# Self-attention with keys and queries split once per group, keys spread into diagonal blocks by DMA, and the maximum taken as the bias of the exponential

## The chip, the cores and the metric

The kernel runs on one core of a Trainium2 chip. TensorE (PE) multiplies matrices into PSUM, VectorE (DVE), ScalarE (ACT) and GpSimd (POOL) work on SBUF and PSUM, SyncE (SP) issues transfers. Each engine takes its instructions in order and waits on semaphores. The metric is device time in microseconds, the median of several executions.

## The reference

The program is one layer of a perceiver: cross-attention of 16 batches of 128 tokens (512 wide) to a context, then self-attention of these tokens, then a mixture of experts. The change is in the self-attention:

```python
def _L0_attn_ref(x, Wq, Wk, Wv):
    b, s, d = x.shape                 # 16, 128, 512; N_HEADS = 16, HEAD_DIM = 32
    def proj(W):
        return (x @ W.T).reshape(b, s, N_HEADS, HEAD_DIM).transpose(0, 2, 1, 3)
    q, k, v = (proj(Wq), proj(Wk), proj(Wv))
    scores = jnp.einsum('bhqd,bhkd->bhqk', q, k) / jnp.sqrt(jnp.float32(d))
    attn = jax.nn.softmax(scores, axis=-1)
    out = jnp.einsum('bhqk,bhkd->bhqd', attn, v)
    return out.transpose(0, 2, 1, 3).reshape(b, s, d)
```

x is the layer norm of the tokens; the result is added to the tokens, which are normed a second time and go to a gate, a shared feed-forward part and the experts.

## The kernel before

The program has three parts in a row: the cross-attention, `self_attention_and_routing`, and the experts. The second takes the 16 batches in four groups of G = 4. `product` (L81 to L83) makes an fp32 product of three matmuls in the format fp32r: high by high, low by high, high by low. So each operand is needed as a high part (a ScalarE copy that rounds) and a low part (raw less high, on VectorE or POOL).

In a group, TensorE projects queries and keys of all four batches: eight blocks of 128 features (`project_qk`), each four times three matmuls of 512 columns into one of the four banks of S (`sa_scores`). ScalarE copies each bank to `qkT` (`project_out`). Then values are projected for a batch at a time (`project_v`).

A head has 32 features, so four heads share a block of 128 partitions. For one matmul to give the scores of four heads apart, the keys of a batch are written into diagonal blocks: partitions 32r to 32r+31 hold head r's keys in columns 128r to 128r+127, and the rest is zero (`k_block`; the buffers are those of `hT_hi`, `hT_lo`, which the feed-forward part uses later, so POOL zeroes them in every group). Per batch, `score_operands_high` makes four copies of 32x512 and one of the queries on ScalarE, `k_low` two of the low blocks on POOL, `score_operands_low` the other two and the queries' on VectorE. There is one such buffer, so a batch's operands are written after the scores of the batch before.

`score` is 4 quads of heads by three matmuls. VectorE takes the maximum of a quad (`maximum`, 128 queries x 4 heads x 128 keys) and writes scores less maximum to `probs` (`shift`). ScalarE takes the exponential of a quad in place (`attend`), which also multiplies by 512^-0.5. TensorE transposes 16 blocks (`turn_probs`), ScalarE copies them to `probsT` (`probsT_out`), TensorE multiplies head by head with the values and a column of ones (`mix`, 128x33 for each of 16 heads). VectorE divides by the sum that the column gives and adds to the tokens (`mix_out`), and norms them (`norm`: statistics, a reciprocal root by POOL, the scaling); TensorE transposes the result (`turn_normed`), ScalarE and VectorE split it (`normed_high`, `normed_low`), SyncE stores it.

The order on each engine is written by hand in its `step`. TensorE: eight projections, two of values, the first batch's scores, two of values, the second's scores, then transposes and mix of the first; after that for each batch the next one's scores, its own transposes, its own mix and the normed tokens of the batch before.

Of the kernel before, what the change touches and what calls it, by code (L numbers as in the profile page):

```python
# [805 lines left out]
def self_attention_and_routing(nc, x1_in, W_qkT, W_vT, W_g, W_s13, W_s2, ident_in, before_in, normed_out, acc_out,  # L806
# [4 lines left out]
    V_ORDER = [(n + G - 1) % G for n in range(G)]  # L811
    VW = HD + 1
    with ExitStack() as stack:
        m = Memory(nc, stack, "sa")
        wqk = [m.sb("wqk_hi", [P, KD, 2 * D], F32R), m.sb("wqk_lo", [P, KD, 2 * D], F32R)]
# [10 lines left out]
        xn = m.sb("xn", [P, 4, D])  # L826
# [6 lines left out]
        qkT = m.sb("qkT", [P, CQ, G * P])  # L833
# [3 lines left out]
        head_max = m.sb("head_max", [P, H])  # L837
        head_inv = m.sb("head_inv", [P, H])
        mixed = m.sb("mixed", [P, D])
        gate = m.sb("gate", [P, G * P])  # L840
        hT = m.sb("hT", [P, G * P])
        hT_hi = m.sb("hT_hi", [P, CF, G * P], F32R)
        hT_lo = m.sb("hT_lo", [P, CF, G * P], F32R)
        acc = m.sb("acc", [P, 2, D])

        logitsT = m.sb("logitsT", [E, G * P])
# [9 lines left out]
        one_hot = m.sb("one_hot", [P, G, TOPK, E])  # L856
# [3 lines left out]
        ranked = m.sb("ranked", [P, G, TOPK, E])  # L860
# [15 lines left out]
        q_hi, q_lo = xnT_hi[:, :, (G - 1) * P:G * P], xnT_lo[:, :, (G - 1) * P:G * P]  # L876
        k_hi, k_lo = hT_hi, hT_lo
# [21 lines left out]
        qk_read = m.tally("qk_read", CQ)  # L899
# [3 lines left out]
        scored = m.tally("scored", 4 * G, 1)  # L903
        k_zeroed = m.tally("k_zeroed", 2)
        qk_hi_done = m.tally("qk_hi_done", 5 * G)
        k_lo_done = m.tally("k_lo_done", 2 * G)
        qk_lo_done = m.tally("qk_lo_done", 3 * G)
        max_done = m.tally("max_done", 4 * G)
        shift_done = m.tally("shift_done", 4 * G)
# [32 lines left out]
        def k_block(t, r):  # L942

            return t[r * HD:(r + 1) * HD, :, r * P:(r + 1) * P]

        def k_raw(j, r):
            return qkT[r * HD:(r + 1) * HD, CQ // 2:CQ, j * P:(j + 1) * P]
# [10 lines left out]
        def _(sp):  # L958
# [19 lines left out]

            def step(g, more):
                for j in range(G):  # L980
                    if more and j == G - 1:
                        sp.wait_ge(probs_turned.sem, probs_turned.value(g, 4 * G))
                        sp.dma_start(x_next, x1_in[bass.ds(g * G + G, G)].rearrange("b p d -> p b d")).then_inc(x_landed.sem, 16)
                    sp.wait_ge(norm_steps.sem, norm_steps.value(g, 3 * (G + j) + 3))
                    sp.dma_start(normed_out[bass.ds((g * G + j) * P, P), :], xn[:, 2 + j % 2, :]).then_inc(normed_stored[j % 2].sem, 16)
# [12 lines left out]
        def _(pool):  # L998
# [4 lines left out]
            nc.gpsimd.memset(counted[:], 0.0)  # L1003
            for j in range(G):
# [20 lines left out]
            def zero_k(g):  # L1025
# [1108 lines left out]
```

## Time and profile before

| | us |
|---|---|
| median of three runs | 1770.86 |
| the three runs | 1767.09 to 1771.77 |
| the profiled execution | 1776.24 |
| its span, first to last instruction | 1774.4 |
| TensorE busy | 1553.0 |
| start of the second group's first projection | 849.81 |
| start of the third group's first projection | 996.76 |

The span is what lies between the first and the last instruction of the profiled execution; its own time is a little longer. A granted clock of 1.00 is TensorE's full 2.4 GHz, 0.5 is 1.2 GHz, and a value between is a stretch that had both. In a table of windows each engine has its busy time in the window and its instructions in brackets. In a timeline, what stands in square brackets is how long the engine was idle before an instruction, and what released it.

### The profile page before, as it was taken

What the parts mean: (1) busy time and instruction counts of PE and PEld (TensorE: products, weight loads), DVE (VectorE), ACT (ScalarE), POOL (GpSimd) and SP (SyncE); (2) the same over time, 40 slices, a digit from 0 to 9 for tenths busy, and PEclk for the clock granted to TensorE, in tenths of its full rate; (3) what the DMA queues carried; (4) which work ended last, traced back from release to release, by engine and by line L of the source; (5) the groups of instructions that cost most, each with busy time, mean ns of one, the idle gap of its engine ahead of it and who ended that gap; (6) DMA issues with size and microseconds to landing.
All of it is one profiled execution on the core that took longest, in us unless ns stands there. A gap on an engine that the chain in (4) does not pass through costs nothing. (4 is left out here: it accounts for less than half of the span.)

```text
span 1774.4 us, 25544 instructions
## 1 busy us (share of the span) xinstructions
PE 1553.0 (88%) x7228; PEld 1240.6 (70%) x7228; DVE 1150.6 (65%) x1731; ACT 933.9 (53%) x1462; POOL 526.7 (30%) x454
## 2 busy tenths in 40 slices
PE   4899999999999994979988987997859999999765
PEld 3677777777777773766776776776748787777544
DVE  5788888788778854654374284455347777676655
ACT  5676776777777742531351252243126666666544
POOL 0111221111122102110510420241326666666443
PEclk8899999999999996968978987996979999999887
DMA  7776666766666635010000001000069999999876
GB/s 244 247 233 227 210 228 224 244 233 228 225 225 208 228 115 203 4 48 7 19 12 35 25 6 42 24 1 25 13 242 265 252 271 263 265 263 246 253 225 205
DMA packets 83335, 289.80 MB, mean 163 GB/s; under 512 B 14833, under 2 KB 15858, under 8 KB 76114
## 3 DMA queue, kind: packets, MB, share of 16 engines
q1 hardware_dynamic: 63282, 246.67, 40.5%
q0 software_dynamic: 20000, 42.55, 11.4%
q8 instruction: 18, 0.29, 0.1%
q14 instruction: 35, 0.29, 0.1%
HBM read 254.77 MB, written 34.41 MB: 163 GB/s over the span
## 5 line engine op out<-in xcount | busy, mean ns | idle before, releaser
L506 DVE TENSOR_TENSOR xa_ctx_lo<-xa_raw,xa_ctx_hi 128x1024 fp32r<-128x1024 f32 x256 | 338.7, 1349 | 59.5 <-ACT xa_ctx_hi L358 58.8
L358 ACT ACTIVATE xa_ctx_hi<-xa_raw 128x1024 fp32r<-128x1024 f32 x256 | 265.8, 1059 | 137.8 <-DMA xa_raw<-ctx_cols 62.2
L1923 DVE TENSOR_TENSOR ex_w_lo<-ex_w_raw,ex_w_hi 128x1024 fp32r<-128x1024 f32 (+1 forms) x96 | 169.8, 1771 | 83.3 <-ACT ex_w_hi L1794 82.0
L81 PE MATMUL ex_up<-ex_w_hi,ex_xT_hi 128*128 128x512 f32 x320 | 140.2, 438 | 40.0 <-DVE ex_w_lo L1923 37.5
L1743 POOL DMA_INDIRECT out<-ex_y,ex_near_pair x64 | 138.7, 2167 | 110.9 <-ACT ex_y L1828 52.1
L1794 ACT ACTIVATE ex_w_hi<-ex_w_raw 128x1024 fp32r<-128x1024 f32 (+1 forms) x96 | 143.2, 1496 | 43.7 <-DMA ex_w_raw<-W_expert 43.6
L308 POOL TENSOR_TENSOR xa_var_eps<-xa_mean_var,xa_eps_pow 128x1 f32<-128x1 f32 x16 | 3.0, 189 | 469.9 <-DVE xa_mean_var L525 469.9
L83 PE MATMUL ex_up<-ex_w_hi,ex_xT_lo 128*128 128x512 f32 x320 | 132.1, 413 | 0.0
L82 PE MATMUL ex_up<-ex_w_lo,ex_xT_hi 128*128 128x512 f32 x320 | 131.9, 412 | 0.0
L81 PE MATMUL xa_scores<-xa_ctx_hi,xa_cw_hi 128*128 128x512 f32 x256 | 103.2, 403 | 6.8 <-DVE xa_cw_lo L506 6.8
L81 PE MATMUL xa_summed<-xa_ctx_hi,xa_probsT_hi 128*128 128x512 f32 x256 | 106.9, 417 | 0.3
L81 PEld LDWEIGHTS ex_up<-ex_w_hi,ex_xT_hi 128*128 128x128 f32 x320 | 64.1, 200 | 55.2 <-issue 43.3
L82 PE MATMUL xa_scores<-xa_ctx_lo,xa_cw_hi 128*128 128x512 f32 x256 | 101.4, 396 | 0.0
L83 PE MATMUL xa_scores<-xa_ctx_hi,xa_cw_lo 128*128 128x512 f32 x256 | 100.9, 394 | 0.0
L83 PE MATMUL xa_summed<-xa_ctx_hi,xa_probsT_lo 128*128 128x512 f32 x256 | 100.8, 394 | 0.0
L82 PE MATMUL xa_summed<-xa_ctx_lo,xa_probsT_hi 128*128 128x512 f32 x256 | 100.8, 394 | 0.0
L1194 DVE TENSOR_TENSOR sa_hT_lo<-sa_qkT,sa_hT_hi 32x512 fp32r<-32x512 f32 x32 | 34.8, 1088 | 91.0 <-ACT sa_hT_hi L1075 90.4
L1923 DVE TENSOR_TENSOR ex_xT_lo<-ex_turn,ex_xT_hi 128x512 fp32r<-128x512 f32 x81 | 55.6, 687 | 56.6 <-ACT ex_xT_hi L1794 56.4
L1020 POOL TENSOR_TENSOR sa_var_eps<-sa_mean_var,sa_eps_pow 128x1 f32<-128x1 f32 x32 | 6.1, 190 | 277.0 <-DVE sa_mean_var L1206 277.0
L1482 PE MATMUL sa_work<-sa_v,sa_probsT 128*128 128x33 f32 x512 | 70.5, 302 | 12.2 <-ACT sa_probsT L1075 12.2
L1482 PEld LDWEIGHTS sa_work<-sa_v,sa_probsT 128*128 128x128 f32 x512 | 68.5, 219 | 16.4 <-issue 12.5
L1740 POOL DMA_INDIRECT ex_xg<-normed_rows,ex_near_pair x64 | 72.1, 1126 | 21.2 <-issue 19.2
(268 smaller groups left out, 4033.9 us busy)
## 6 DMA issues: line engine op xcount, KB each, us to landing
ex_w_raw<-W_expert SPq DMA_DIRECT2D x50, 1536.0 KB, 9.2
xa_raw<-ctx_cols SPq DMA_DIRECT2D x128, 512.0 KB, 4.6
xa_raw<-ctx_rows SPq DMA_DIRECT2D x128, 512.0 KB, 4.6
out<-sa_acc SPq DMA_DIRECT2D x18, 256.0 KB, 2.0
xa_x_in<-x SPq DMA_DIRECT2D x16, 256.0 KB, 5.4
xa_raw<-W_lT SPq DMA_DIRECT2D x8, 512.0 KB, 4.6
x_rows<-xa_x SPq DMA_DIRECT2D x16, 256.0 KB, 5.1
normed_rows<-sa_xn SPq DMA_DIRECT2D x16, 256.0 KB, 2.0
```

The costliest lines, as they stand in the source:

```text
L81: nc.tensor.matmul(out, sh, mh, start=first, stop=False)
L82: nc.tensor.matmul(out, sh, ml, start=False, stop=False)
L83: return nc.tensor.matmul(out, sl, mh, start=False, stop=last)
L358: return nc.scalar.activation(out, src, ACT.Copy)
L506: return V.tensor_tensor(out, raw, hi.bitcast(F32), ALU.subtract)
L1020: nc.gpsimd.tensor_tensor(var_eps[:], mean_var[:, 1:2], eps_pow[:, 0:1], ALU.add).then_inc(rstd_steps.sem, 1)
L1194: return V.tensor_tensor(out, raw, hi.bitcast(F32), ALU.subtract)
L1482: last = nc.tensor.matmul(work[h // 8][:, (h % 8) * VW:(h % 8 + 1) * VW], probsT[:, h, :], v[:, j, h, :], start=True, stop=True)
L1740: pool.indirect_dma_start(xg[:, u, :], None, normed, bass.IndirectOffsetOnAxis(ap=pairs, axis=0)).then_inc(gathered[u], 16)
L1743: pool.indirect_dma_start(out, bass.IndirectOffsetOnAxis(ap=pairs, axis=0), y[:, u, :], None, compute_op=ALU.add).then_inc(added, 16)
L1794: return nc.scalar.activation(out, src, ACT.Copy)
L1923: return V.tensor_tensor(out, raw, hi.bitcast(F32), ALU.subtract)
```

## The change

Keys are projected first and split once for the whole group, out of PSUM: `keys_high` on ScalarE (128x512, four times) and `keys_low` on VectorE. They lie in buffers that share memory with tensors of other stages. Then values are projected for all four batches, then queries into the four other banks, and the queries are split out of PSUM as well, multiplied by 512^-0.5 in the split: the first batch's 128 columns in one piece, the other 384 in another.

The diagonal blocks are written by SyncE's transfers from SBUF to SBUF, eight a batch (four blocks, high and low), each 32 partitions x 4 x 128 values, 64 KB. There are two pairs of buffers: a new one, zeroed once at the start by POOL, and `hT_hi`, `hT_lo`, zeroed per group as before. The first two batches' blocks are written when the keys are split; the third's when the first's scores are done; the fourth's, in SyncE's order, behind the store of the first batch's normed tokens and after the second's scores.

The maximum is negated and goes as a bias into the exponential, which reads PSUM; a bias is one value a partition, so a quad is four exponentials of 128x128 in place of one of 128x512, and no shift is left. POOL's `k_low` is gone.

The order in a turn of the loop goes by quarters: the next batch's scores are put quad by quad between transposes and mixes of this batch, and `norm` is taken apart into `moments` and `normed`, with one maximum in between.

```diff
@@ -808,10 +808,23 @@
+        with nc.sbuf_tensor("sa_k_hi", [P, KD, G * P], F32R) as k_hi, nc.sbuf_tensor("sa_k_lo", [P, KD, G * P], F32R) as k_lo, \
+                nc.sbuf_tensor("sa_q0_hi", [P, KD, P], F32R) as q0_hi, nc.sbuf_tensor("sa_q0_lo", [P, KD, P], F32R) as q0_lo:
+            pass
...
+        spread = [[m.sb("spread_hi", [P, CF, 4 * P], F32R), m.sb("spread_lo", [P, CF, 4 * P], F32R)], [hT_hi, hT_lo]]
...
+            def spread_keys(g, j):
+                if j < 2:
+                    sp.wait_ge(k_hi_done.sem, k_hi_done.value(g, KD))
+                    if j:
+                        sp.wait_ge(k_zeroed.sem, k_zeroed.value(g, 2))
+                else:
+                    sp.wait_ge(scored.sem, scored.value(g, 4 * (j - 1)))
+                for part, k in enumerate((k_hi, k_lo)):
+                    if j == 0 and part:
+                        sp.wait_ge(k_lo_done.sem, k_lo_done.value(g, KD))
+                    for r in range(4):
+                        rows = slice(r * HD, (r + 1) * HD)
+                        sp.dma_start(spread[j % 2][part][rows, :, r * P:(r + 1) * P].bitcast(F32), k[rows, :, j * P:(j + 1) * P].bitcast(F32))\
+                            .then_inc(k_spread[j % 2].sem, 16)
+
             def step(g, more):
+                spread_keys(g, 0)
+                spread_keys(g, 1)
                 for j in range(G):
+                    if j + 2 < G:
+                        spread_keys(g, j + 2)
...
+            for t in spread[0]:
+                nc.gpsimd.memset(t[:].bitcast(F32), 0.0)
...
+            def first_queries_high(g, c):
+                act.wait_ge(qk_done.sem, qk_done.value(g, KD + c + 1))
+                nc.scalar.activation(q0_hi[:, c, :], q_out(c)[:, 0:P], ACT.Copy, scale=SCALE).then_inc(q0_hi_done.sem, 1)
+
+            def queries_high(g, c):
+                act.wait_ge(qk_done.sem, qk_done.value(g, CQ))
+
+                act.wait_ge(q0_lo_done.sem, q0_lo_done.value(g, c + 1))
+                nc.scalar.activation(q_hi[:, c, P:G * P], q_out(c)[:, P:G * P], ACT.Copy, scale=SCALE).then_inc(q_hi_done.sem, 1)
...
+            def exps(g, j, c):
+                if j == 0 and c == 0:
+                    act.wait_ge(x_moved.sem, x_moved.value(g, 0))
+                act.wait_ge(max_done.sem, max_done.value(g, 4 * j + c + 1))
+                act.wait_ge(probs_turned.sem, probs_turned.value(g, 4 * (j - 1) + c + 1))
                 for r in range(4):
-                    copy(k_block(k_hi, r), k_raw(j, r)).then_inc(qk_hi_done.sem, 1)
-                if j == 0:
-                    act.wait_ge(v_done.sem, v_done.value(g, 1))
-                copy(q_hi, qkT[:, 0:CQ // 2, j * P:(j + 1) * P]).then_inc(qk_hi_done.sem, 1)
-
-            def attend(g, j):
-                for c in range(4):
-                    act.wait_ge(shift_done.sem, shift_done.value(g, 4 * j + c + 1))
-                    four = probs[:, 4 * c:4 * c + 4, :]
-                    nc.scalar.activation(four, four, ACT.Exp, scale=float(D) ** -0.5).then_inc(exp_done.sem, 1)
-
-            def probsT_out(g, j):
-                for q in range(4):
-                    act.wait_ge(probs_turned.sem, probs_turned.value(g, 4 * j + q + 1))
-                    act.wait_ge(mixed_done.sem, mixed_done.value(g, j))
-                    copy(probsT[:, q * 4:q * 4 + 4, :], turn[q % 2][:].rearrange("p (h t) -> p h t", h=4)).then_inc(probsT_read.sem, 1)
+                    h = 4 * c + r
+                    last = nc.scalar.activation(probs[:, h, :], S[:, c, r * P:(r + 1) * P], ACT.Exp, bias=neg_max[:, h:h + 1])
+                last.then_inc(exp_done.sem, 1)
...
-                for c in range(CQ):
-                    project_out(g, c)
-                score_operands_high(g, 0)
-                score_operands_high(g, 1)
-                attend(g, 0)
+                for c in range(KD):
+                    keys_high(g, c)
                 act.wait_ge(w_lo, NW + 1)
+                first_queries_high(g, 0)
+                first_queries_high(g, 1)
+                exps(g, 0, 0)
+                first_queries_high(g, 2)
+                exps(g, 0, 1)
+                first_queries_high(g, 3)
+                for c in range(KD):
+                    queries_high(g, c)
+                exps(g, 0, 2)
+                exps(g, 0, 3)
                 for j in range(G):
-                    probsT_out(g, j)
-                    if j + 2 < G:
-                        score_operands_high(g, j + 2)
+                    probsT_out(g, j, 0)
+                    probsT_out(g, j, 1)
                     if j + 1 < G:
-                        attend(g, j + 1)
+                        exps(g, j + 1, 0)
+                    probsT_out(g, j, 2)
+                    if j + 1 < G:
+                        exps(g, j + 1, 1)
+                    probsT_out(g, j, 3)
+                    if j + 1 < G:
+                        exps(g, j + 1, 2)
                     if j:
                         normed_high(g, G + j - 1)
+                    if j + 1 < G:
+                        exps(g, j + 1, 3)
...
-                maximum(0)
-                for c in range(4):
-                    if c < 3:
-                        maximum(c + 1)
-                    shift(c)
...
+            def maximum(g, j, c):
+                dve.wait_ge(scored.sem, scored.value(g, 4 * j + c + 1))
+                V.tensor_reduce(neg_max[:, 4 * c:4 * c + 4], S[:, c, :].rearrange("p (r n) -> p r n", n=P), AX.X, ALU.max,
+                                negate=True).then_inc(max_done.sem, 1)
...
+                for j in range(G):
+                    if j:
+                        mix_out(g, j - 1)
+                        moments(g, G + j - 1)
                     if j + 1 < G:
-                        maximum_and_shift(g, j + 1)
-                    if j + 2 < G:
-                        score_operands_low(g, j + 2)
-                    mix_out(g, j)
+                        maximum(g, j + 1, 0)
+                    if j:
+                        normed(g, G + j - 1)
                     if j + 1 < G:
+                        for c in range(1, 4):
+                            maximum(g, j + 1, c)
+                    if j:
                         normed_low(g, G + j - 1)
-                    norm(g, G + j)
-                normed_low(g, 2 * G - 2)
+                mix_out(g, G - 1)
+                norm(g, 2 * G - 1)
...
-                for c in range(CQ):
-                    project_qk(g, c)
+                for c in range(KD):
+                    project_k(g, c)
                 pe.wait_ge(w_lo, 4)
-                project_v(g, 0)
-                project_v(g, 1)
-                score(g, 0)
-                project_v(g, 2)
-                project_v(g, 3)
-                score(g, 1)
-                turn_probs(g, 0)
-                mix(g, 0)
-                for j in range(1, G):
+                for n in range(G):
+                    project_v(g, n)
+                project_q(g, 0)
+                project_q(g, 1)
+                score(g, 0, 0)
+                project_q(g, 2)
+                score(g, 0, 1)
+                project_q(g, 3)
+                score(g, 0, 2)
+                score(g, 0, 3)
+                for j in range(G):
+                    turn_probs(g, j, 0)
+                    turn_probs(g, j, 1)
                     if j + 1 < G:
-                        score(g, j + 1)
-                    turn_probs(g, j)
-                    mix(g, j)
-                    turn_normed(g, G + j - 1)
+                        score(g, j + 1, 0)
+                    mix(g, j, 0)
+                    if j + 1 < G:
+                        score(g, j + 1, 1)
+                    turn_probs(g, j, 2)
+                    mix(g, j, 1)
+                    if j + 1 < G:
+                        score(g, j + 1, 2)
+                    turn_probs(g, j, 3)
+                    if j + 1 < G:
+                        score(g, j + 1, 3)
+                    if j:
+                        turn_normed(g, G + j - 1)
+                    mix(g, j, 2)
+                    mix(g, j, 3)
```

TensorE, in the last of the four groups, at the border between one batch's scores and the next one's, before: `sa_hT_hi`, `sa_hT_lo` are the diagonal blocks, `sa_xnT` here the queries, `sa_work` the mix, `sa_xn` the normed tokens.

```order
L81 MATMUL sa_scores<-sa_hT_hi,sa_xnT_hi 128x512
L82 MATMUL sa_scores<-sa_hT_lo,sa_xnT_hi 128x512
L83 MATMUL sa_scores<-sa_hT_hi,sa_xnT_lo 128x512
L1474 MATMUL sa_turn<-sa_ident,sa_probs 128x128 x16
L1482 MATMUL sa_work<-sa_v,sa_probsT 128x33 x16
L1429 MATMUL sa_turn<-sa_ident,sa_xn 128x128 x4
L81 MATMUL sa_scores<-sa_hT_hi,sa_xnT_hi 128x512
L82 MATMUL sa_scores<-sa_hT_lo,sa_xnT_hi 128x512
L83 MATMUL sa_scores<-sa_hT_hi,sa_xnT_lo 128x512
```

And after, the second half of the second batch's turn in the same group, with the third batch's scores: `sa_spread` are the new diagonal blocks, `sa_xn_second` the normed tokens.

```order
L1522 MATMUL sa_turn<-sa_ident,sa_probs 128x128 x4
L1533 MATMUL sa_work<-sa_v,sa_probsT 128x33 x4
L81 MATMUL sa_scores<-sa_spread_hi,sa_xnT_hi 128x512
L82 MATMUL sa_scores<-sa_spread_lo,sa_xnT_hi 128x512
L83 MATMUL sa_scores<-sa_spread_hi,sa_xnT_lo 128x512
L1522 MATMUL sa_turn<-sa_ident,sa_probs 128x128 x4
L81 MATMUL sa_scores<-sa_spread_hi,sa_xnT_hi 128x512
L82 MATMUL sa_scores<-sa_spread_lo,sa_xnT_hi 128x512
L83 MATMUL sa_scores<-sa_spread_hi,sa_xnT_lo 128x512
L1468 MATMUL sa_turn<-sa_ident,sa_xn_second 128x128 x4
L1533 MATMUL sa_work<-sa_v,sa_probsT 128x33 x8
L1522 MATMUL sa_turn<-sa_ident,sa_probs 128x128 x8
```

The twelve score matmuls that stood together now stand in threes, between mixes of four heads and transposes in fours; the last eight heads of a mix stay together, and the next batch's transposes follow them.

ScalarE in the same group, the exponentials and copies between two mixes, before: `sa_probsT` are copies of transposed probabilities, `sa_hT_hi` and `sa_xnT_hi` the high parts of keys and queries.

```order
L1110 ACTIVATE sa_probs<-sa_probs 128x512 x4
L1075 ACTIVATE sa_probsT<-sa_turn 128x512 x4
L1075 ACTIVATE sa_hT_hi<-sa_qkT 32x4x128 x4
L1075 ACTIVATE sa_xnT_hi<-sa_qkT 128x4x128
L1110 ACTIVATE sa_probs<-sa_probs 128x512 x4
```

And after, one turn of the loop: `sa_xnT_hi` is now the high part of the normed tokens.

```order
L1088 ACTIVATE sa_probsT<-sa_turn 128x512 x2
L1127 ACTIVATE sa_probs<-sa_scores,sa_neg_max 128x128 x4
L1088 ACTIVATE sa_probsT<-sa_turn 128x512
L1127 ACTIVATE sa_probs<-sa_scores,sa_neg_max 128x128 x4
L1088 ACTIVATE sa_probsT<-sa_turn 128x512
L1127 ACTIVATE sa_probs<-sa_scores,sa_neg_max 128x128 x4
L1088 ACTIVATE sa_xnT_hi<-sa_turn 128x4x128
L1127 ACTIVATE sa_probs<-sa_scores,sa_neg_max 128x128 x4
```

The copies of keys and queries are gone from the loop, and each quad's exponentials (four in place of one) stand behind one copy of transposed probabilities.

## Rows read from the trace of the kernel before

**Rows 1.** Busy time of the engines over the span, from the page.
```profile
PE 1553.0 (88%) x7228; PEld 1240.6 (70%) x7228; DVE 1150.6 (65%) x1731; ACT 933.9 (53%) x1462; POOL 526.7 (30%) x454
```

**Rows 2.** Windows of the second self-attention group, by stretch.
```profile
core 0: us, PE busy (x) PEld busy (x) DVE busy (x) ACT busy (x) POOL busy (x), PEclk, DMA share, GB/s
849.81:872.21 22.40, 22.40 (x97) 17.99 (x96) 0.69 (x1) 4.82 (x8) 17.65 (x17) 1.00 0.05 13
849.81:891.24 41.43, 39.62 (x170) 31.31 (x169) 15.01 (x21) 13.80 (x23) 24.97 (x22) 1.00 0.03 7
891.24:942.60 51.36, 40.47 (x230) 34.99 (x228) 33.99 (x67) 23.32 (x41) 8.46 (x12) 0.73 0.10 36
942.60:996.76 54.16, 48.58 (x208) 36.83 (x209) 26.43 (x70) 10.35 (x19) 2.95 (x8) 0.88 0.05 20
```

**Rows 3.** Windows inside the loop of that group, same columns.
```profile
891.24:894.50 3.26, 2.18 (x17) 1.64 (x15) 2.56 (x5) 2.32 (x5) 0.00 (x0) 1.00 0.00 0
894.50:899.40 4.90, 4.35 (x32) 4.22 (x32) 4.27 (x6) 4.80 (x9) 2.74 (x2) 0.81 0.00 0
899.40:904.50 5.10, 5.08 (x12) 4.03 (x13) 3.55 (x10) 0.15 (x1) 0.76 (x2) 0.51 0.00 0
928.20:932.60 4.40, 3.66 (x16) 3.00 (x16) 1.17 (x3) 2.39 (x4) 0.74 (x2) 0.61 0.15 60
```

**Rows 4.** Timeline of TensorE in that group: start, duration, work, idle before, releaser.
```profile
888.39 0.50 PE L81 MATMUL sa_scores<-sa_hT_hi,sa_xnT_hi 128*128 128x512 f32 x1 [0.18 <-DVE sa_xnT_lo L1194]
...
891.24 1.04 PE L1474 MATMUL sa_turn<-sa_ident,sa_probs 128*128 128x128 f32 x8
...
894.57 4.35 PE L1482 MATMUL sa_work<-sa_v,sa_probsT 128*128 128x33 f32 x32 [0.86 <-ACT sa_probsT L1075]
...
928.27 3.66 PE L1474 MATMUL sa_turn<-sa_ident,sa_probs 128*128 128x128 f32 x16 [2.12 <-DVE sa_xnT_lo L1194]
...
937.37 1.09 PE L1429 MATMUL sa_turn<-sa_ident,sa_xn 128*128 128x128 f32 x4
...
942.60 1.12 PE L1429 MATMUL sa_turn<-sa_ident,sa_xn 128*128 128x128 f32 x4 [4.14 <-DVE sa_xn L1211]
```

**Rows 5.** Timeline of VectorE and ScalarE in that loop, same columns.
```profile
925.28 0.21 DVE L1255 RECIPROCAL sa_head_inv<-sa_work 128x8 f32<-128x8 f32 x1 [2.70 <-PE sa_work L1482]
...
928.75 0.18 DVE L1206 BATCH_NORM_AGGREGATE sa_mean_var<-sa_stats 128x2 f32<-128x6 f32 x1
...
910.72 2.17 ACT L1110 ACTIVATE sa_probs<-sa_probs 128x512 f32<-128x512 f32 x4
```

**Rows 6.** Lines by form, that group: count, busy, mean ns, idle before.
```profile
L1232 DVE TENSOR_TENSOR sa_probs<-sa_scores,sa_head_max 128x512 f32<-128x512 f32 x16 | 10.6, 683 | 1.2 <-PE sa_turn L1474 1.2
...
L1194 DVE TENSOR_TENSOR sa_hT_lo<-sa_qkT,sa_hT_hi 32x512 fp32r<-32x512 f32 x8 | 8.0, 994 | 25.7 <-ACT sa_hT_hi L1075 25.6
...
L1075 ACT ACTIVATE sa_qkT<-sa_scores 128x512 f32<-128x512 f32 x8 | 4.8, 597 | 16.8 <-PE sa_scores L83 16.8
...
L1110 ACT ACTIVATE sa_probs<-sa_probs 128x512 f32<-128x512 f32 x16 | 9.0, 619 | 1.1 <-DVE sa_probs L1232 1.1
...
L1172 ACT ACTIVATE sa_shifted<-sa_shifted 128x128 f32<-128x128 f32 x1 | 0.3, 310 | 2.9 <-DVE sa_top_shifted L1301 2.9
```

**Rows 7.** Tile xa_probs of the cross-attention: exponentials with a bias (min/median/max ns).
```profile
L375 ACT ACTIVATE xa_probs<-xa_scores,xa_neg_max x64: 676/687/696, 35.6 to 640.3; 128x512 f32<-128x512 f32 x64
```

**Rows 8.** DMA issues: SyncE's at the start, and KB and us to landing.
```profile
0.80 0.88 SPq L230 DMA_DIRECT2D xa_x_in<-x  x2
...
ex_ident<-ident SPq DMA_DIRECT2D x1, 64.0 KB, 2.0
...
sa_ident<-ident SPq DMA_DIRECT2D x1, 64.0 KB, 4.9
```

**Rows 9.** Start of the self-attention: a memset and a store of SyncE.
```profile
676.71 1.80 POOL L1029 MEMSET sa_hT_lo<- 128x2048 f32 x1
...
674.85 0.40 SPq L965 DMA_DIRECT2D pair_of_slot<-sa_empty_near  x1
```

More of the change, by code:

```diff
@@ L810, in self_attention_and_routing @@
     CF = 512 // P
-    V_ORDER = [(n + G - 1) % G for n in range(G)]
     VW = HD + 1
@@ L940, in self_attention_and_routing, with q_out @@
         x_next = stage[0].rearrange("p (j d) -> p j d", j=G)
[L942 to L947, printed above, removed]
+        def q_out(c):
+            return (turn + work)[c][:]
         def flat(ap):
@@ L1428, in turn_normed @@
                 for k in range(KD):
-                    last = nc.tensor.transpose(turn[n % 2][:, k * P:(k + 1) * P], xn[:, 2 * (n // G) + j % 2, k * P:(k + 1) * P], ident[:])
+                    last = nc.tensor.transpose(turn[n % 2][:, k * P:(k + 1) * P], (xn_second if n >= G else xn_first)[:, j % 2, k * P:(k + 1) * P], ident[:])
                 last.then_inc(turned.sem, 1)
@@ L1468, in turn_probs @@
-            def turn_probs(g, j):
-                pe.wait_ge(xnT_lo_done.sem, xnT_lo_done.value(g, G if j == 0 else G + max(0, j - 1)))
-                for q in range(4):
-                    pe.wait_ge(exp_done.sem, exp_done.value(g, 4 * j + q + 1))
-                    pe.wait_ge(probsT_read.sem, probsT_read.value(g, 4 * j + q - 1))
-                    for t in range(4):
-                        last = nc.tensor.transpose(turn[q % 2][:, t * P:(t + 1) * P], probs[:, 4 * q + t, :], ident[:])
-                    last.then_inc(probs_turned.sem, 1)
@@ L1477, in mix, with score @@
-            def mix(g, j):
-                pe.wait_ge(probsT_read.sem, probsT_read.value(g, 4 * j + 4))
-                pe.wait_ge(v_read.sem, v_read.value(g, G))
-                pe.wait_ge(mix_steps.sem, mix_steps.value(g, 6 * j))
-                for h in range(H):
+                from_tokens(work[n % 2][:], n, (xnT_hi, xnT_lo), wv, KD).then_inc(v_done.sem, 1)
+            def score(g, j, c):
+                pe.wait_ge(k_spread[j % 2].sem, k_spread[j % 2].value(g, 16 * 8 * (j // 2 + 1)))
+                if j == 0:
+                    pe.wait_ge(k_lo_done.sem, k_lo_done.value(g, c + 1))
+                    pe.wait_ge(q0_lo_done.sem, q0_lo_done.value(g, c + 1))
+                    q = q0_hi[:, c, :], q0_lo[:, c, :]
+                else:
+                    pe.wait_ge(exp_done.sem, exp_done.value(g, 4 * (j - 1) + c + 1))
+                    pe.wait_ge(q_lo_done.sem, q_lo_done.value(g, KD))
+                    q = q_hi[:, c, tokens_of(j)], q_lo[:, c, tokens_of(j)]
+                product(nc, S[:, c, :], q, (spread[j % 2][0][:, c, :], spread[j % 2][1][:, c, :]), True, True).then_inc(scored.sem, 1)
@@ new lines, in turn_probs @@
+            def turn_probs(g, j, q):
+                if q == 0:
+                    pe.wait_ge(xnT_lo_done.sem, xnT_lo_done.value(g, G if j == 0 else G + max(0, j - 1)))
+                if j == 0 and q < 2:
+                    pe.wait_ge(q_lo_done.sem, q_lo_done.value(g, q + 1))
+                pe.wait_ge(exp_done.sem, exp_done.value(g, 4 * j + q + 1))
+                pe.wait_ge(probsT_read.sem, probsT_read.value(g, 4 * j + q - 1))
+                for t in range(4):
+                    last = nc.tensor.transpose(turn[q % 2][:, t * P:(t + 1) * P], probs[:, 4 * q + t, :], ident[:])
+                last.then_inc(probs_turned.sem, 1)
@@ L1482, in mix @@
+            def mix(g, j, q):
+                pe.wait_ge(probsT_read.sem, probsT_read.value(g, 4 * j + q + 1))
+                if j == 0:
+                    pe.wait_ge(v_read.sem, v_read.value(g, G))
+                    pe.wait_ge(q_lo_done.sem, q_lo_done.value(g, 3 + q // 2))
+                else:
+                    pe.wait_ge(mix_steps.sem, mix_steps.value(g, 6 * (j - 1) + 2 + 3 * (q // 2)))
+                for h in range(4 * q, 4 * q + 4):
                     last = nc.tensor.matmul(work[h // 8][:, (h % 8) * VW:(h % 8 + 1) * VW], probsT[:, h, :], v[:, j, h, :], start=True, stop=True)
-                last.then_inc(mixed_done.sem, 1)
+                if q == 3:
+                    last.then_inc(mixed_done.sem, 1)
```

172 lines of the change are left out of this document (79 added, 93 removed).

## The prediction

> **What bounds the kernel now.** I read the page's busy shares first, then a table of windows over one of the four groups, then each engine's order of time inside the group's loop. TensorE is busy 88% of the span [rows 1], but the share mixes stages. The changed stage is the four passes of the self-attention group; I work with the second, whose start and the next one's bound the windows of [rows 2], and take the others to be like it. It has three stretches: projections and first scores, 41.43 us at full clock with TensorE busy 39.62; the loop of transposes, mixes and scores, 51.36 us, busy 40.47, clock 0.73; gate and feed-forward, 54.16 us, untouched. So the first stretch is bound by TensorE's own work, and the loop by two things. One is the clock: inside the loop it is 1.00 in the transposes behind a score (891.24 to 894.50), 0.81 while the mix runs alone (894.50 to 899.40), 0.51 through the scores after it, and recovers [rows 3]. The other is the relay: the timeline shows TensorE waiting for a ScalarE copy before a mix, 2.12 before the last transposes and 4.14 before the last turn [rows 4], while VectorE's 32-row splits spent 25.7 us idle behind ScalarE's [rows 6].
>
> **The change part by part, per group.**
>
> *Engines off the end.* VectorE loses 16 shifts (10.6) and eight 32-row splits (8.0) [rows 6] and gets twelve short splits, estimated at 6. ScalarE loses eight copies of the projection (4.8) and 20 operand copies and gets 12 short ones. Both had idle time, so this is worth only what lies on the chain below. VectorE was gapless in the loop's first half, so half of its loss counts, through the chain.
>
> *First stretch.* TensorE now does twelve projections and one batch's scores and nothing waits for the operands' splits in between. Eight projections take 22.40 [rows 2], 2.80 each, twelve 33.6; a score 2.85 (888.39 to 891.24 [rows 4]); 0.3 for a wait at the first quad: 36.8 against 41.43, **gain 4.6**. What goes is the second score of the stretch (moved into the loop) and its waits.
>
> *Exponentials.* Sixteen of 128x512 become 64 of 128x128 with a bias, from PSUM. No row has that. The nearest: 128x128 without bias 0.31 [rows 6]; a bias and an accumulator at 128x512 take 0.687 [rows 7] against 0.597 of a plain PSUM copy [rows 6], so +0.09: 0.40 alone. In a row four 128x512 with mean 0.619 [rows 6] took 2.17 [rows 5], 0.10 overlap each: 0.30 from start to start, **1.2 for a quad**. Bounds: 0.91 (the short row, overlapped) and 2.4 (each as long as a long one).
>
> *Loop.* New chain of one turn (batches 1 and 2): mix_out and moments 3.05 (925.28 to 928.93 less a low pass of 0.6 in between [rows 5]), the next maximum 0.6, exps of a quad 1.2, a copy of transposed probabilities 0.6, exps 1.2, copy 0.6, exps 1.2, high and low of the normed tokens 0.6 and 0.7: 9.7. TensorE's own work in a turn at full clock: scores 2.85, 16 transposes 2.1 (8 in 1.04 [rows 4]), mix 3.5 (4.35 x 0.81 [rows 3, 4]), turn_normed 0.5: 9.0. The chain is longer, so a turn is 9.7. The first has no mix_out, but two quads of exps stand ahead of its first copies on ScalarE: 2.4, then four copies 2.4, two quads 2.4, a score's quarter 0.7, half a mix 1.75, and 1.1 for hand-overs, 10.8. The last has no scores: 7.2 to the mix's end and the old tail, 937.37 to 942.60 [rows 4], 5.2: 12.4. Sum 42.6 against 51.36: **gain 8.8**. Hand-overs in the middle turns are not counted; the exps' bounds are wider.
>
> *Clock.* The 42.6 is at full clock, and the loop before had 0.73. The new order breaks the mixes into fours of heads between scores and transposes, but the last two fours of each batch stay together. I keep a part: one batch's scores at the low level (1.2 GHz) (5.10 [rows 3] less 2.85, 2.25), half a mix (1.75) and 1.5 for transposes: **loss 5.5**. Bounds: nothing, and everything low. For the latter, doubling TensorE's work: scores 5.1, transposes 4.2, mix 7.0, turn 1.1, so turns of 16.3, 17.4, 17.4 and 12.3 + 5.2: 68.6, 26.0 more than at 2.4 GHz. 5.5 is 21% of it; before, a clock of 0.73 is about half of the time at the low level. The last batch's transposes, alone on TensorE from 928.20 to 932.60, have a mean of 0.61 [rows 3], above the low level's 0.5: there the clock rose with nothing else to raise it.
> The Trainium skill ("TensorE: Matmul & The Clock Gate", Part 4: PE-mode transpose) says that transposes don't engage the full clock, since they don't count as busy in the same way. By that the loop, with more transposes between the scores, would run low: the price is that of the second rival below. The trace disagrees: the clock rose within a stretch of transposes alone.
>
> *Spreading the keys by DMA.* Per batch SyncE issues eight transfers of 64 KB, SBUF to SBUF, in place of engine copies. Issue: two in 0.88 [rows 8], so 0.44 each, 3.5 for eight; landing between 2.0 and 4.9 after issue, which 64 KB rows show [rows 8]. So 5.5 to 8.4 a batch. Cover: the keys are split after four projections (849.81 + 11.2, and a copy: 861.5), and batches 0 and 1 are issued from there, landed by 870 and 874. They are needed six projections later (877.8) and at the first turn's third step (36.8 + 1.1: 887.7). Batch 2 waits for the first batch's scores (886.6) and is needed one turn later, 898.5: 12 of room for 8.4. Batch 3 stands on SyncE behind the store of the normed tokens, which waits for VectorE's mix_out, moments and maximum some 4.5 into the second turn, and is needed 10.8 after that turn's start: room 6 for 5.5 to 8.4. I charge 0, bound 2 a group. If the cover of batches 0 and 1 were gone, all of the 5.5 to 8.4 would stand before the first score.
>
> *Once.* Two POOL memsets of 128x2048, 1.80 each [rows 9], now precede the setup on which SyncE's first stores and the weight loads behind them wait (674.85 [rows 9]). Charge **3.0**, bounds 0 (hidden behind the loads of x) and 3.6.
>
> **Sum.** Per group 4.6 + 8.8 - 5.5 = 7.9, four groups 31.6, less 3.0: 28.6. The profiled execution took 1776.24 (span 1774.4, 1.8 around it): 1747.6. It lies 5.4 above the median 1770.86, so I give 1742.
>
> **The rivals.**
> 1. *Full clock throughout.* For it: the transposes behind a score kept 1.00 [rows 3]. Against: every mix of before let it fall. Four times 13.4 less 3.0 is 50.6: 1720.
> 2. *The interleaved loop stays at 1.2 GHz* (the other side). Mechanism: pieces of mix between short scores never hold what a whole batch's scores held; the place is the four turns. Against: scores did raise the clock, and so did transposes [rows 3]. Price: loop 68.6 against 51.36, +17.2, front -4.6, so +12.6 a group, four +50.4, +3.0: 1824. It decides from the point where 12.65 (4.6 + 8.8 - 0.75) of the 26.0 is paid, 49%.
> 3. *The eight transfers run one after another.* If each took 2.0, 32 of them from 861.5 end at 925.5, and the last batch's scores want theirs at 908.2: 17.3 late, in which the clock's 5.5 are hidden. 17.3 - 13.4 = 3.9 a group, and 3.0: 18.6, so 1789. It decides from 1.85 us a transfer. Against: issues stand 0.44 apart, and the engines' share of DMA in the loop is 0.10 [rows 2].
> The Trainium skill ("DMA: Bandwidth & Descriptors", Rules for kernel authors) has it that transfers under 64 KB pay mostly overhead and should be put together. These stand at that size. The trace agrees on the overhead (2.0 for 64 KB [rows 8]) and shows no queue of such transfers.
> 4. *The relay takes it back:* exps at 0.52 each (2.1 a quad, +0.9 on nine quads of the chain) pay 8 a group, all of the net gain: 1771 to 1774. For it: each hand-over crosses three engines. Against: the 0.31 row.
>
> **How the numbers follow.** Forecast 0.60, full clock 0.15, low clock 0.08, serial transfers 0.07, relay 0.10. Less than 0.3% (5.3 us; the three runs before span that) can't be told from no change. Faster 0.77 (the first two and a little of the relay), same 0.08, slower 0.15. The forecast's own range, 1728 to 1760: down by the exps' floor (0.3 x 9 x 4 = 11) and the memsets (3); up by a clock loss of 9 instead of 5.5 (14) and 1 us of late transfers a group (4). Two in ten left out: low clock and serial transfers above, full range 1716 to 1770, which takes in full clock and most of the relay.
>
> **What would show it.** First stretch of a group near 36.8 from its first projection to its first transpose of probabilities; loop 48, its clock from 0.8 to 0.95; exps at 0.30 from start to start; TensorE's idle time in the loop put down to ScalarE's copies and VectorE's normed tokens; no score waiting for a DMA; first projection some 3 later. Wrong if the loop's clock is below 0.75, if a score waits for a spread transfer, or if exps stand over 0.4 apart.

## The result, and the profile after

The changed kernel takes 1761.64 us (median of 11 runs) against 1775.52 in 11 runs of the kernel before: a ratio of 0.9921 (95% interval 0.9900 to 0.9941), 13.9 us faster where 28.6 were forecast. The time lies 1.6 above the forecast's own range (1728 to 1760) and inside its full range (1716 to 1770); the gain is a little under half of the forecast one.

The profiled execution took 1773.39, the slowest of its runs, and is only 2.85 shorter than that of before. So the stages are compared, not the totals. First the windows of the second group, which answer to [rows 2]: its three stretches, and then the four turns of its loop.

```profile
core 0: us, PE busy (x) PEld busy (x) DVE busy (x) ACT busy (x) POOL busy (x), PEclk, DMA share, GB/s
848.12:884.90 36.78, 36.69 (x158) 29.01 (x156) 9.66 (x17) 7.73 (x21) 19.36 (x18) 1.00 0.14 36
884.90:937.58 52.68, 42.04 (x242) 37.01 (x241) 26.05 (x56) 25.73 (x76) 2.98 (x8) 0.76 0.18 55
937.58:991.49 53.91, 48.45 (x209) 36.88 (x209) 25.88 (x69) 10.36 (x19) 2.95 (x8) 0.88 0.05 19
884.90:900.17 15.27, 13.33 (x61) 11.56 (x61) 5.01 (x9) 8.90 (x29) 0.00 (x0) 0.66 0.13 34
900.17:910.15 9.98, 8.87 (x66) 7.83 (x66) 6.70 (x15) 6.85 (x21) 0.76 (x2) 1.00 0.19 57
910.15:925.19 15.04, 13.58 (x64) 11.93 (x65) 6.76 (x14) 7.04 (x22) 0.74 (x2) 0.66 0.10 32
925.19:937.58 12.39, 6.26 (x55) 5.68 (x53) 7.58 (x19) 2.95 (x6) 1.48 (x4) 0.82 0.32 106
```

The first stretch is what was forecast, 36.78. The loop is 1.3 longer than before instead of 3.3 shorter. The second and fourth turns match their full-clock sums (9.98 for 9.7, 12.39 for 12.4); the first and third take 15 at a mean clock of 0.66. The other groups are alike, but for the first group's first turn (13.74 at 0.75) and the last group's third (15.96 at 0.68). TensorE's timeline shows what it did ahead of them; columns as in [rows 4].

```profile
886.70 0.47 PE L81 MATMUL sa_scores<-sa_hT_hi,sa_xnT_hi 128*128 128x512 f32 x1 [0.71 <-DVE sa_xnT_lo L1267]
...
888.86 1.92 PE L1533 MATMUL sa_work<-sa_v,sa_probsT 128*128 128x33 f32 x8 [1.23 <-ACT sa_probsT L1088]
890.59 0.77 PE L81 MATMUL sa_scores<-sa_hT_hi,sa_xnT_hi 128*128 128x512 f32 x1
891.16 0.63 PE L82 MATMUL sa_scores<-sa_hT_lo,sa_xnT_hi 128*128 128x512 f32 x1
...
901.31 0.39 PE L82 MATMUL sa_scores<-sa_spread_lo,sa_xnT_hi 128*128 128x512 f32 x1
...
912.67 0.80 PE L81 MATMUL sa_scores<-sa_hT_hi,sa_xnT_hi 128*128 128x512 f32 x1 [1.46 <-DMA sa_hT_lo<-sa_k_lo]
913.27 0.63 PE L82 MATMUL sa_scores<-sa_hT_lo,sa_xnT_hi 128*128 128x512 f32 x1
...
937.58 1.11 PE L1468 MATMUL sa_turn<-sa_ident,sa_xn_second 128*128 128x128 f32 x4 [4.87 <-DVE sa_xn_second L1244]
```

In the first turn TensorE waits 0.71 for the queries' low parts and 1.23 for ScalarE's first copies; in the third 1.46 for the last batch's diagonal blocks. Behind the 1.23 and the 1.46 the matmuls of 512 columns stand at 0.63, where they take 0.39 in the second turn, at a clock of 1.00. The windows show that the clock fell within the first of these two waits and at the end of the second:

```profile
884.90:888.70 3.80, 2.02 (x12) 1.33 (x11) 2.94 (x6) 2.88 (x11) 0.00 (x0) 1.00 0.27 69
888.80:898.90 10.10, 10.04 (x38) 8.96 (x39) 2.05 (x3) 4.78 (x16) 0.00 (x0) 0.50 0.10 26
899.05:912.60 13.55, 11.05 (x84) 9.78 (x83) 8.98 (x21) 9.02 (x27) 0.76 (x2) 1.00 0.20 58
912.70:922.80 10.10, 10.10 (x36) 8.80 (x37) 2.99 (x6) 3.52 (x12) 0.74 (x2) 0.50 0.07 26
933.20:937.58 4.38, 0.00 (x1) 0.00 (x1) 3.02 (x8) 0.00 (x0) 0.74 (x2) 0.50 0.54 209
```

The last row is the end of the fourth turn, in which TensorE waits for VectorE: the low level costs nothing there. ScalarE's timeline says why the copies are late, and SyncE's why the blocks are.

```profile
885.66 1.14 ACT L1127 ACTIVATE sa_probs<-sa_scores,sa_neg_max 128x128 f32<-128x128 f32 x4 [0.54 <-DVE sa_neg_max L1259]
887.18 1.14 ACT L1127 ACTIVATE sa_probs<-sa_scores,sa_neg_max 128x128 f32<-128x128 f32 x4 [0.39 <-DVE sa_neg_max L1259]
888.20 1.10 ACT L1088 ACTIVATE sa_probsT<-sa_turn 128x512 f32<-128x512 f32 x2
```

```profile
905.58 0.36 SPq L1009 DMA_DIRECT2D normed_rows<-sa_xn_second  x1
906.07 2.54 SPq L996 DMA_DIRECT2D sa_hT_hi<-sa_k_hi  x4
908.65 2.52 SPq L996 DMA_DIRECT2D sa_hT_lo<-sa_k_lo  x4
```

Two quads of exponentials, each with a wait for its maximum, stand ahead of the copies. The last batch's eight transfers are issued behind the store at 905.58, 0.64 apart, and their data are there at 912.67.

The four groups are 6.3, 3.6, 3.4 and 0.1 shorter than before (143.77, 143.37, 143.36 and 151.09 against 150.06, 146.95, 146.76 and 151.21, from first projection to first projection, the last to the experts' first matmul): 13.4 together. From the first load of x to the first projection it is 29.89 (674.46 to 704.35) against 27.19: 2.7 lost. That makes 10.7, which the interval of the ratio (10.5 to 17.8) holds. The experts, whose code is untouched, took 485.6 of the span here and 479.7 before, and between 472.4 and 485.6 over all profiles of this study: so a single pair of profiles can't show the total.

### The profile page after: what moved, and what is told of

It reads as the page before. It is cut to its first block and busy times, and to the rows that moved or that the text cites. A ratio compares the mean times of both kernels' runs of the same rounds, so it can differ in the third digit from the quotient of the medians.

```text
span 1771.6 us, 25670 instructions
## 1 busy us (share of the span) xinstructions
PE 1554.1 (88%) x7228; PEld 1246.1 (70%) x7228; DVE 1092.5 (62%) x1667; ACT 919.2 (52%) x1590; POOL 485.2 (27%) x424
## 5 line engine op out<-in xcount | busy, mean ns | idle before, releaser
L1810 POOL DMA_INDIRECT out<-ex_y,ex_near_pair x64 | 135.0, 2109 | 113.0 <-ACT ex_y L1895 50.8
L83 PE MATMUL ex_up<-ex_w_hi,ex_xT_lo 128*128 128x512 f32 x320 | 133.5, 417 | 0.0
L1127 ACT ACTIVATE sa_probs<-sa_scores,sa_neg_max 128x128 f32<-128x128 f32 x256 | 73.4, 381 | 37.9 <-DVE sa_neg_max L1259 37.9
L1259 DVE TENSOR_REDUCE sa_neg_max<-sa_scores 128x4 f32<-128x512 f32 x64 | 43.7, 688 | 66.3 <-PE sa_scores L83 65.4
L1533 PEld LDWEIGHTS sa_work<-sa_v,sa_probsT 128*128 128x128 f32 x512 | 77.2, 231 | 10.5 <-ACT sa_probsT L1088 8.6
L1807 POOL DMA_INDIRECT ex_xg<-normed_rows,ex_near_pair x64 | 75.9, 1186 | 22.1 <-issue 18.9
```

The costliest lines, as they stand in the source:

```text
L83: return nc.tensor.matmul(out, sl, mh, start=False, stop=last)
L1127: last = nc.scalar.activation(probs[:, h, :], S[:, c, r * P:(r + 1) * P], ACT.Exp, bias=neg_max[:, h:h + 1])
L1259: V.tensor_reduce(neg_max[:, 4 * c:4 * c + 4], S[:, c, :].rearrange("p (r n) -> p r n", n=P), AX.X, ALU.max, negate=True).then_inc(max_don ...
L1533: last = nc.tensor.matmul(work[h // 8][:, (h % 8) * VW:(h % 8 + 1) * VW], probsT[:, h, :], v[:, j, h, :], start=True, stop=True)
L1807: pool.indirect_dma_start(xg[:, u, :], None, normed, bass.IndirectOffsetOnAxis(ap=pairs, axis=0)).then_inc(gathered[u], 16)
L1810: pool.indirect_dma_start(out, bass.IndirectOffsetOnAxis(ap=pairs, axis=0), y[:, u, :], None, compute_op=ALU.add).then_inc(added, 16)
```

## The experiments

Two theories stood at first. **W**: the clock falls behind TensorE's waits, so a wait costs itself and the turn behind it. **I**: it falls because scores and mixes are taken apart into quarters. Ratios are to the kernel before, run on the same chip. Windows of turns are those of the second group where nothing else is said.

**The last batch's blocks early.**

```diff
 def step(g, more):                      # SyncE
     spread_keys(g, 0)
     spread_keys(g, 1)
+    for j in range(2, G):
+        spread_keys(g, j)
     for j in range(G):
-        if j + 2 < G:
-            spread_keys(g, j + 2)
```

> SyncE issues the fourth batch's blocks as soon as the second batch's scores are done, ahead of the store of the first batch's normed tokens; nothing else changes. The third turn of the loop took 15.0 us in the changed kernel (forecast 9.7), of which 1.5 are a wait for these blocks. Theory W (the clock falls behind TensorE's waits): with the wait gone the third turn keeps 1.00 and falls to about 10, -5 a group, -20 in all: near 1742. Theory I (the clock falls because scores and mixes are taken apart into quarters, whatever the waits): only the wait goes, -1.5 a group, the turn's mean clock stays near 0.66: near 1756.

Measured: 1760.95, ratio 0.9902 (0.9870 to 0.9933), no change against the changed kernel. Its turns:

```profile
885.13:901.12 15.99, 14.04 (x61) 12.27 (x61) 5.02 (x9) 8.92 (x29) 0.00 (x0) 0.64 0.18 45
901.12:915.49 14.37, 14.37 (x65) 12.86 (x66) 6.84 (x14) 7.19 (x21) 0.76 (x2) 0.57 0.13 41
915.49:925.16 9.67, 8.89 (x66) 7.84 (x65) 6.68 (x15) 6.85 (x22) 0.75 (x2) 1.00 0.07 27
```

The third turn came back as W says, 9.67 at 1.00, but the second fell to 14.37 at 0.57, with TensorE busy all through it: no wait there to blame. The low level of the first turn went on into the second. The third and fourth groups do the same; in the first group the second turn kept 1.00 (9.93). W is right on the turn and wrong on the sum; I names the sum and misses both turns.

**The copies first.**

```diff
-    exps(g, 0, 2)                       # ScalarE
-    exps(g, 0, 3)
     for j in range(G):
         probsT_out(g, j, 0)
         probsT_out(g, j, 1)
+        if j == 0:
+            exps(g, 0, 2)
+            exps(g, 0, 3)
```

> In the first turn ScalarE takes the first two copies of transposed probabilities ahead of the last two quads of exponentials; nothing else changes. The first turn took 15.3 us, with waits of 0.7 and 1.2 in front of its first score and first mix. Theory W: the 1.2 goes and the clock holds, first turn about 10.5, -4.8 a group: near 1743. Theory I: the 1.2 goes, the clock stays near 0.66 in that turn: near 1757.

Measured: 1742.24, ratio 0.9798 (0.9770 to 0.9826). The first turn is 9.0 to 9.1 at 1.00 in all four groups. Here are its first three turns in the second group, and the third turn of the third group.

```profile
887.68:896.72 9.04, 8.33 (x62) 7.49 (x61) 5.01 (x9) 8.17 (x28) 0.00 (x0) 1.00 0.22 58
896.72:906.67 9.95, 8.89 (x67) 7.84 (x66) 6.68 (x15) 7.27 (x23) 0.76 (x2) 1.00 0.19 57
906.67:917.35 10.68, 9.13 (x65) 7.86 (x65) 6.88 (x15) 7.01 (x22) 0.74 (x2) 1.00 0.14 45
1039.30:1054.29 14.99, 13.47 (x65) 11.80 (x65) 6.79 (x14) 6.99 (x22) 0.74 (x2) 0.66 0.10 32
```

Theory W holds for the first turn. The third is less simple; in the two groups its wait for the blocks is the same to the hundredth:

```profile
909.22 0.50 PE L81 MATMUL sa_scores<-sa_hT_hi,sa_xnT_hi 128*128 128x512 f32 x1 [1.49 <-DMA sa_hT_lo<-sa_k_lo]
...
1041.85 0.79 PE L81 MATMUL sa_scores<-sa_hT_hi,sa_xnT_hi 128*128 128x512 f32 x1 [1.49 <-DMA sa_hT_lo<-sa_k_lo]
```

One of the two turns keeps 1.00, the other has 0.66, as have, nearly, the third turns of the other two groups (17.6 and 16.3, with waits of 3.31 and 2.73). A wait of this length can bring the clock down and need not.

**Both, and the memsets late.** The two edits together, and `spread[0]`'s memsets moved behind the four `inverse_spread` of the first group (the first batch's transfers wait for them).

> The two edits above together, and the two memsets of the new buffers moved behind the setup and the first norms of POOL. The memsets alone: first projection 2.7 earlier by the difference of the two traces. Theory W: -20 - 19 - 2.7, near 1720. Theory I: -6 - 5 - 2.7, near 1748.

Measured: 1731.23, ratio 0.9724 (0.9701 to 0.9747). Groups of 136.1, 132.9, 133.5 and 141.6: near W, short of its 1720. Two things miss. Last turns of 12.9, 13.1 and 17.0 at 0.75, 0.74 and 0.50 stand in the first, third and fourth groups. And the start is not shorter, 30.0: VectorE's and POOL's timelines show why.

```profile
698.66 3.73 DVE L1244 TENSOR_SCALAR sa_xn_first<-sa_x,sa_mean_var,sa_rstd 128x512 f32<-128x512 f32 x1 [1.06 <-POOL sa_rstd L1046]
...
698.57 1.80 POOL L1057 MEMSET sa_spread_hi<- 128x2048 f32 x1
700.31 1.80 POOL L1057 MEMSET sa_spread_lo<- 128x2048 f32 x1
```

The scaling of the last batch, 0.55 elsewhere, takes 3.73 and ends 0.3 behind POOL's second memset: what the setup gained was lost there.

**Whole scores in the loop.** The loop's order as before, the rest as changed. The lines that these replace are not shown.

```diff
 for j in range(G):                      # TensorE
+    if j + 1 < G:
+        for c in range(4):
+            score(g, j + 1, c)
+    for q in range(4):
+        turn_probs(g, j, q)
+    for q in range(4):
+        mix(g, j, q)
+    if j:
+        turn_normed(g, G + j - 1)
...
 for j in range(G):                      # ScalarE
+    for q in range(4):
+        probsT_out(g, j, q)
+    if j + 1 < G:
+        for c in range(4):
+            exps(g, j + 1, c)
+    if j:
+        normed_high(g, G + j - 1)
```

> The changed kernel with the loop's order as before (a batch's scores in one piece, then all transposes, then the whole mix; ScalarE: four copies, then four quads of exponentials): splits, transfers and biased exponentials stay. Theory I: the clock holds through a whole score, loop clock above 0.8, loop below 49 of the changed kernel's 52.7: near 1745. Theory W: the waits for the copies ahead of each mix remain, clock near the 0.73 of before, loop 50 to 53: 1755 to 1762.

Measured: 1770.84, ratio 0.9946 (0.9924 to 0.9969). The loop's clock is 0.70 to 0.74, the level that W named, but not by the waits that it named: no wait over 0.3 stands ahead of any mix. The groups are 147.9, 142.2, 144.5 and 150.3. The expected lengths were ill put, since the second batch's scores now lie ahead of the loop (first stretch 41.4, loop 46.3 to 49.8). Over the four groups that is 10.1 less than before, where the changed kernel has 13.4 (19.3 in the last experiment): as long as the changed kernel's first and third turns fall, the quarters add 3 to 9 us in all.

**Work put into the wait.** If the wait itself is the cause, useless matmuls in it must help.

```diff
 def score(g, j, c):
     ...
+    if j == 1 and c == 0:
+        for _ in range(2):
+            product(nc, S[:, c, :], q, (spread[j % 2][0][:, c, :], spread[j % 2][1][:, c, :]), True, True)
     product(nc, S[:, c, :], q, (spread[j % 2][0][:, c, :], spread[j % 2][1][:, c, :]), True, True).then_inc(scored.sem, 1)
```

> The changed kernel with added work: in each group TensorE computes the first quad of the second batch's scores three times instead of once (the same values into the same bank), which covers the 1.2 us in which it waited for ScalarE's copies in the first turn. ScalarE's order is that of the changed kernel. Theory W (the wait itself lets the clock fall): the first turn keeps 1.00 and falls from 15.3 to about 10.5 although 1.4 us of work were added; the third turn as it happens to fall; near 1745. Theory O (it was ScalarE's order that helped in the kernel with the copies first, not the clock): first turn 15.3 to 16.7, near 1765.

Measured: 1745.54, ratio 0.9842 (0.9806 to 0.9878).

```profile
884.53:895.07 10.54, 9.83 (x67) 8.53 (x67) 5.01 (x9) 8.44 (x28) 0.00 (x0) 1.00 0.19 50
895.07:905.05 9.98, 8.98 (x67) 7.91 (x66) 6.64 (x14) 7.30 (x23) 0.76 (x2) 0.98 0.19 57
905.05:920.37 15.32, 14.73 (x64) 12.83 (x65) 6.81 (x14) 7.18 (x22) 0.74 (x2) 0.57 0.10 31
```

With 1.4 us of added work the first turn is 10.5 to 10.6 at full clock in all four groups, 4.7 less (3.2 in the first group). ScalarE's order, which this kernel has from the changed one, isn't the cause. The total alone wouldn't show it: the changed kernel has 0.9921 in one series and 0.9879 (0.9845 to 0.9912) in the other, below, and the second interval overlaps with this one.

**The same with the blocks early** (the edits of the first and the fifth experiment).

> The added scores of f1 together with the early issue of the last batch's blocks. Theory W: first turn about 10.5 and second and third about 10 at 1.00, a group near 134.5: near 1738 with 1.4 us of useless work in each group. Theory O: first turn near 16.7, second turn low as in e1, a group near 144: near 1760.

Measured: 1725.33, ratio 0.9721 (0.9691 to 0.9752); groups of 136.8, 133.3, 135.6 and 139.1. The first three turns are 10.5 to 10.6, 9.6 to 9.9 and 9.5 to 9.6, at 1.00 in every group. The early blocks, worth nothing alone, are worth 20 here: what they give shows only once the first turn holds the clock. And against the first experiment, which differs by the added work alone, 0.9721 for 0.9902 is some 32 us less, far clear of both intervals.

**Whole scores with the blocks early.**

> Whole scores in the loop (order as before the change) together with the last batch's blocks issued early: against the kernel with both edits it differs in the order of the loop (and the first copies, which have no exponentials behind them here, and the place of the memsets). Theory W: the waits of the old order (1.7 ahead of the second batch's scores, the copies ahead of each mix, 2.2 ahead of the last transposes) keep the clock near 0.75, a group near 142: near 1765. Theory I (quarters lower the clock by themselves): whole scores are as good as quarters without waits, a group near 134: near 1735.

Measured: 1754.47, ratio 0.9868 (0.9840 to 0.9896), between the two. Clock 0.72 to 0.77, groups of 144.1, 139.4, 139.5 and 151.4. The waits that W counted on are not there; TensorE, then two windows of the second group:

```profile
901.76 1.03 PE L1515 MATMUL sa_turn<-sa_ident,sa_probs 128*128 128x128 f32 x8
903.05 1.14 PE L1515 MATMUL sa_turn<-sa_ident,sa_probs 128*128 128x128 f32 x8 [0.25 <-ACT sa_probsT L1088]
904.03 3.80 PE L1526 MATMUL sa_work<-sa_v,sa_probsT 128*128 128x33 f32 x32
...
901.76:907.35 5.59, 5.34 (x48) 5.03 (x46) 2.34 (x4) 4.69 (x15) 0.18 (x1) 1.00 0.12 47
907.45:910.75 3.30, 3.30 (x13) 2.82 (x13) 1.23 (x3) 1.99 (x7) 0.00 (x0) 0.50 0.00 0
```

The clock falls at the end of the whole mix, with 0.25 of waiting in 5.6 us of transposes and mix. So it can fall without a wait too, behind a long run of small matmuls; neither theory had that. Without waits for blocks, quarters are worth 4 to 12 us a group over whole scores (544.8 for the four groups of the kernel above, 574.4 here), at a loop clock of 0.96 against 0.76 in the second group.

**A start without a collision.** The memsets of `spread[0]` right behind the setup; those of `hT_hi` and `hT_lo` behind a wait for the last batch's scaling; copies first and blocks early as above.

> The kernel with copies first, blocks early, and the memsets of the new buffers right behind the setup; the other buffers' memsets wait until the last batch of the first group is normed. Start of the self-attention (first load of x to first projection): 27.2 as before the change in place of 30.0, so 2.8 less than in e3; groups as there: near 1728.

Measured: 1727.41, ratio 0.9705 (0.9674 to 0.9735). The start is 27.7, the 3.73 is gone, the groups are those of the third experiment. It is faster than the kernel before and than the changed one.

**Work put into the last turn**, on top of that.

```diff
+def fill(c):
+    j = G - 1
+    product(nc, S[:, c, :], (q_hi[:, c, tokens_of(j)], q_lo[:, c, tokens_of(j)]),
+            (spread[j % 2][0][:, c, :], spread[j % 2][1][:, c, :]), True, True)
...
+score(g, j + 1, 0) if j + 1 < G else fill(0)      # and so for the other quads
```

> The kernel of f3 with added work in each group's last turn: the last batch's four quads of scores are computed once more where the other turns have the next batch's. The last turn of f3 took 12.2, 12.2, 13.0 and 16.9 at 0.88 to 0.51. Theory W (TensorE's clock, not its work, sets these turns): 12.2 in all four groups, 5 to 6 us less than f3 although 2.85 of work a group are added: near 1722. If the last turn is bound by TensorE's work: 15 in each, about +6: near 1733.

Measured: 1720.94, ratio 0.9687 (0.9651 to 0.9723). The last turn is 13.7 to 13.8 in all groups: neither number. It levels the 16.9 down and the 12.2 up, and the four together are 55.0 for 54.4. The time can't be told from the kernel without it. Against 12.2, 1.5 of the 2.85 that were added show, at mean clocks of 0.84 to 0.96.

**The changed kernel again**, beside that.

> The changed kernel unaltered, beside f5 on one chip: 1762 (0.992 of before); groups near 143.5 with first turns of about 15.3 and third turns of about 15.0.

Measured: 1758.23, ratio 0.9879 (0.9845 to 0.9912): 21 us faster than the kernel before, where the first series gave 14. The first three groups repeat to 0.8 us. In the fourth the third turn took 10.38 at 1.00 with a wait of 1.35 for its blocks, where the profile above had a wait of 2.61 and 15.96. So an execution can differ from the next by 5 us by one such turn.

## Why the prediction was wrong

1. *First stretch*: 36.8 forecast, 36.78 measured. Right, though the 0.3 put down for a wait was work: TensorE is busy 36.69 of it.
2. *Exponentials*: 1.2 a quad from start to start forecast; four take 1.14 in all, single ones 0.38 (0.40 forecast). Right.
3. *Turns at full clock*: 10.8, 9.7, 9.7, 12.4 forecast. The second and fourth were 9.98 and 12.39 in the kernel itself; the fourth's mean of 0.82 is its wait at the end. The first is 10.5 with the wait filled and the third 9.5 to 9.7 with the blocks early. The lengths of the relay came out, and the rival by which it takes the gain back is out.
4. *Clock, "loss 5.5"*: this is the step that failed. The loop lost 52.68 - 42.6 = 10.1: 4.5 in the first turn, 0.3 in the second, 5.3 in the third. I spread a part of the low level over scores, mixes and transposes because the clock of before fell while the mix ran alone [rows 3]. For whole mixes that holds, even without a wait (whole scores with the blocks early); for the new order the runs put the loss elsewhere: in the changed kernel two of four turns were low over most of their length, each behind a wait of TensorE, and the second turn kept 1.00 with the same pieces of mix. For the first turn this is shown from both sides: taking the wait away (15.3 to 9.0) and filling it with useless work (15.3 to 10.5) both bring the clock back. I had the wait in the sum, as 1.1 of hand-overs and two quads ahead of the copies, but priced it as its own length. The loop's clock was 0.76 where 0.8 to 0.95 was forecast.
   The rule that I weighed (the Trainium skill, "TensorE: Matmul & The Clock Gate", Part 4: PE-mode transpose, by which transposes don't engage the full clock) does not decide by itself: turns with sixteen transposes in them stand at 1.00 throughout. Whether the transposes have a part in the falls behind whole mixes, no run separates.
5. *Spreading, "0, bound 2 a group"*: the wait was 1.46, in the bound, since eight transfers take 6.6 from first issue to use (0.64 apart, where [rows 8] gave 0.44). What it cost with the clock was 5.3 in the third turn, more than the bound. Its cover, the store's place in SyncE's queue, was named, and a score that waits for a spread transfer was one of the signs of being wrong; the loss behind the wait was not named. The rival with transfers one after another is out: eight took 6.6, not 16.
   The Trainium skill ("DMA: Bandwidth & Descriptors", Rules for kernel authors) says that transfers under 64 KB pay mostly overhead; these stand at that size. The trace agrees: 64 KB took 2.1 to land, and the 256 KB stores of the normed tokens 2.0.
6. *Once*: 3.0 forecast, 2.7 measured, and 0.5 of it left when the memsets are placed apart.

Of the forecast 31.6 in the groups, 13.4 came (19.3 in the profile of the last experiment). The time that I gave full clock throughout, with a chance of 0.15 (1720, 0.971 of before), is near what the kernel takes once two orders and the start are mended, 0.9705, though its loops stand at 0.81 to 0.96.

Two things stay open. The level that a turn has doesn't follow from its waits alone: the same 1.49 led to 1.00 and to 0.66, the second turn of the first experiment stayed low with no wait, and the third turns of the second and third groups in the two kernels with both edits have 0.86 to 0.87 with none: there the clock fell at the end of the second turn, 1.8 to 2.0 behind that turn's wait of 1.0, which the second turns of other groups passed at 1.00. What decides the moment of a fall or a rise was not settled. And the experts' 13 us between profiles were not looked into.

## What to carry to other kernels

Where a stage alternates dense matmuls with small ones, price a wait of TensorE ahead of it not by its length alone: a turn behind it at half the clock, or two as in the first experiment, can come on top, and need not (with the same 1.49 one turn took 10.7 and another 15.0). Test that by filling the wait with useless matmuls: if the turn gets shorter, the clock is the cost. A long run of small matmuls can bring the clock down without a wait, so put dense ones between. Of two such waits in a row, mending the later alone can show nothing while the earlier still brings the clock down. When a queue (here SyncE's) mixes transfers that are needed soon with stores that wait for late results, put the transfers first.

## What the runs showed of the hardware

Added work made the kernel faster: 1.4 us of repeated matmuls a group brought the first turns, 13.7 in one group and 15.3 in three, down to 10.5, and with the blocks early the program from 0.9902 to 0.9721 of the kernel before. A wait of 1.49 left the clock at 1.00 once and at a mean of 0.66 once. With sixteen transposes and a whole mix in a row it fell at their end, although TensorE waited only 0.25 in them. A scaling on VectorE of 128x512 took 3.73 in place of 0.55 while POOL cleared 128x2048 values twice. A transfer of 32 partitions by 4 rows of 512 bytes within SBUF took 0.64 of SyncE's time to issue, where a plain one took 0.44, and landed 2.1 after its issue.
